# Centring layer 1's weights and bias once, in place of a row mean per output block

**Profiler page.** How to read it: one execution, slowest core, us unless ns; L and a number is a source line. 1 busy time by engine, 2 the same in 40 slices (tenths; PEclk the granted TensorE clock), 3 DMA queues, 4 the chain that set the end, 5 groups by cost and what they waited for, 6 DMA issues and landing times. The chain is left out here.

```text
span 3148.2 us, 17626 instructions
## 1 busy us (share of the span) xinstructions
PE 460.7 (15%) x3241; PEld 419.2 (13%) x3241; DVE 2329.0 (74%) x4677; ACT 185.8 (6%) x313; POOL 2261.4 (72%) x2225
## 2 busy tenths in 40 slices
PE   1100000000001002300000130200000003554555
PEld 1000000000001002300000130200000003454444
DVE  9887988898797558865878866795737415777778
ACT  0000000000000011001010000200100000111111
POOL 7777777777767677477475777777777777777770
PEclk9999999999999996655555565655555556676767
DMA  1223232222492242367343224003111034555553
GB/s 34 24 24 51 30 30 24 31 25 24 54 32 26 46 126 47 79 101 145 104 130 116 52 35 97 26 22 83 55 40 54 25 74 112 139 140 138 147 128 89
DMA packets 370989, 216.88 MB, mean 69 GB/s; under 512 B 257938, under 2 KB 329016, under 8 KB 370872
## 3 DMA queue, kind: packets, MB, share of 16 engines
q0 software_dynamic: 73968, 74.33, 14.0%
q1 hardware_dynamic: 206334, 76.90, 12.8%
q10 hardware_dynamic: 90570, 64.49, 8.8%
HBM read 130.49 MB, written 92.41 MB: 71 GB/s over the span
## 5 line engine op out<-in xcount | busy, mean ns | idle before, releaser
L979 POOL DMA_INDIRECT arena<-in_x_dram,arena x784 | 800.6, 1021 | 262.6 <-issue 256.3
L1174 POOL DMA_INDIRECT arena<-x_d,arena x392 | 412.7, 1053 | 126.6 <-issue 126.6
L1003 POOL DMA_INDIRECT arena<-rec_d,e_idx x341 | 347.9, 1020 | 103.9 <-issue 103.3
L1044 POOL DMA_INDIRECT x_d<-arena x325 | 321.9, 990 | 101.8 <-issue 101.5
L1017 POOL DMA_INDIRECT arena<-hist_d,arena x199 | 202.6, 1018 | 115.9 <-issue 59.1
L1509 PE MATMUL ps_all<-arena 128*128 128x128 f32 x1176 | 229.8, 382 | 166.4 <-DVEq L2785 166.4
L1509 PEld LDWEIGHTS ps_all<-arena 128*128 128x128 f32 x1176 | 220.5, 292 | 177.8 <-issue 167.9
L1384 PE MATMUL ps_all<-ident,arena 128*128 128x128 f32 x236 | 63.7, 432 | 828.1 <-DVEq L1591 828.1
L1943 DVE TENSOR_TENSOR ps_all<-arena,ps_all 128x640 f32<-128x640 f32 (+4 forms) x160 | 73.8, 513 | 115.7 <-DMA arena<-hist_d,arena 113.3
L1384 PEld LDWEIGHTS ps_all<-ident,arena 128*128 128x128 f32 x236 | 43.3, 218 | 847.6 <-DVEq L1591 847.6
L1011 POOL DMA_INDIRECT arena<-rec_d,arena x100 | 102.2, 1022 | 58.5 <-issue 30.2
(11 more groups left out here) (434 smaller groups left out, 2120.3 us busy)
## 6 DMA issues: line engine op xcount, KB each, us to landing
x_d<-arena ACTq DMA_DIRECT2D x48, 520.0 KB, 3.0
arena<-x_d SPq DMA_DIRECT2D x48, 520.0 KB
arena<-in_x_dram,arena POOLq DMA_INDIRECT x784
rec_d<-arena ACTq DMA_DIRECT2D x14, 896.0 KB, 10.8
arena<-in_x_dram ACTq DMA_DIRECT2D x48, 256.0 KB
out_dram<-arena ACTq DMA_DIRECT2D x48, 256.0 KB, 2.5
hist_d<-arena SPq DMA_DIRECT2D x9, 1120.0 KB, 9.7
arena<-m_d SPq DMA_DIRECT2D x196, 51.0 KB
```

The costliest lines, as they stand in the source:

```text
L979: nc.gpsimd.indirect_dma_start(hidden[h][:, c, a * C:(a + 1) * C], None, x, bass.IndirectOffsetOnAxis(ap=gx[:, a, g * GC + c:g * GC + c + ...
L1003: nc.gpsimd.indirect_dma_start(rec[:, REC_AT[k] + c, :], None, rec_d, bass.IndirectOffsetOnAxis(ap=e_idx[:, at:at + 1], axis=0), bounds_ch ...
L1044: nc.gpsimd.indirect_dma_start(x1_d[0:N], bass.IndirectOffsetOnAxis(ap=rec[:, c, 66:67].bitcast(I32), axis=0), rec[:, c, 0:XW], None, boun ...
L1174: nc.gpsimd.indirect_dma_start(got[h][:, c, :], None, x1_d[0:N], bass.IndirectOffsetOnAxis(ap=src_g[:, at:at + 1], axis=0), bounds_check=N ...
```

**Starting point.**

| what | us |
|---|---|
| median of 3 runs (lowest to highest: 3142.99 to 3146.95) | 3143.45 |
| profiled execution, its own time | 3150.28 |
| span of its profile | 3148.2 |
| VectorE (DVE) busy | 2329.0 (74%) |
| GpSimd (POOL) busy | 2261.4 (72%) |
| TensorE matmuls (PE) busy | 460.7 (15%) |
| ScalarE (ACT) busy | 185.8 (6%) |

**Computes.**

```python
msg = (feat * out_deg ** -0.5)[src] + edgeFeat
agg = segment_sum(msg, dst)
rst = (agg @ weight) * in_deg ** -0.5 + bias
x = _layernorm(x + rst, axis=-1)

def _layernorm(x, axis=-1, eps=1e-05):
    m = jnp.mean(x, axis=axis, keepdims=True)
    v = jnp.var(x, axis=axis, keepdims=True)
    return (x - m) / jnp.sqrt(v + eps)
```

**Modification.** In place of a sum, a mean and a subtraction for the rows of every layer-1 block, the mean over the 32 output features is subtracted once from the bias and from each row of the weights, after they are loaded. A row's mean is linear in them, so what is added to a zero-mean layer-0 row has a mean of zero as well. The signal that a block is centred now follows the add. A slower path for inputs that do not fit the fast one, which does not run on these inputs, gets the centring of its own table.

```diff
             v.wait_ge(s_weights, 80)
+            for tile, sums, n in ((bias_b[:], small[:, 5:6], 1), (wblk[:], small[:, 8:12], P // C)):
+                rows = tile.rearrange("p (k f) -> p k f", f=C)
+                step(V.tensor_reduce(sums, rows, AX.X, ALU.add))
+                step(V.tensor_scalar(sums, sums, 1.0 / C, None, ALU.mult))
+                step(V.tensor_tensor(rows, rows, sums.unsqueeze(2).to_broadcast([P, n, C]), ALU.subtract))
...
                 step(V.tensor_tensor(u["y"], ps_sum[n % 3].rearrange("p (r f) -> p r f", f=C), u["x"][:, :, 0:C], ALU.add))
                 v.sem_inc(s_added, 1)
-                step(V.tensor_reduce(u["sum"], u["y"], AX.X, ALU.add))
-                step(V.tensor_scalar(u["mean"], u["sum"], 1.0 / C, None, ALU.mult))
-                V.tensor_tensor(u["y"], u["y"], bc(u["mean"]), ALU.subtract).then_inc(s_centred, 1)
+                v.sem_inc(s_centred, 1)
```

More of the change, by code:

```diff
@@ L2717, in _ @@
                                           bias_b[0:GP].unsqueeze(1).to_broadcast([GP, GR, C]), ALU.add))
+                    gstep(V.tensor_reduce(g_w[0:GP, 0:GR], g_wide[0:GP, :, 0:C], AX.X, ALU.add))
+                    gstep(V.tensor_scalar(g_w[0:GP, 0:GR], g_w[0:GP, 0:GR], 1.0 / C, None, ALU.mult))
+                    gstep(V.tensor_tensor(g_wide[0:GP, :, 0:C], g_wide[0:GP, :, 0:C],
+                                          g_w[0:GP, 0:GR].unsqueeze(2).to_broadcast([GP, GR, C]), ALU.subtract))
                     transfer()
```

**Outcome.** The edit hardly moved the run time (-0.32%).

| | us |
|---|---|
| before, median of 8 runs (3142.99 to 3147.96) | 3144.84 |
| after, median of 8 runs (3131.98 to 3137.08) | 3136.49 |
| ratio after / before, 95% interval | 0.9968 (0.9959 to 0.9977) |
| before, second set, median of 24 runs | 3142.64 |
| after, second set, median of 7 runs | 3132.27 |

The kernel became 8 to 10 us faster. The two profiles lie 13.2 us apart, more than the medians do: the profiled execution of before (3150.28 us) was slower than all its timed runs, so the whole spans are a poor measure here, and stretches within layer 1 are compared instead.

What follows compares the result with a forecast made beforehand. VectorE was taken to set the pace after the third-last group's gathers land; eight blocks times 1.65 us, 13 us, less 1.5 us for six operations, net about 12 us, gave 3131.5 us, range 3125 to 3138 us.

Steps and rivals of the forecast that it cites:

- Most of the removed work only lengthens waits: Layer 1's gather stage: most of about 79 us taken from VectorE in 49 blocks only lengthens its waits for gathers.
- Which eight blocks count: After the third-last group's gathers land: eight blocks, 3 + 2 + 3, pass their saving on; the others lose it to waits.
- twelve blocks: Blocks remaining after the third-last group's gathers land at 3029.6 us; VectorE was said to set their pace.
- 1.65 us per block: Saving per late layer-1 block: three removed operations and their step waits, 1.53 us, plus the wait after the add.
- The sum: Layer 1's end: eight blocks times 1.65 us, 13 us, less 1.5 us for six short operations, net about 12 us.
- The stretches in between are of fixed length: Between the eight saving places, where VectorE waits for TensorE or the last store: no change in length was counted.
- 1.5 us for the six operations that centre weights and bias once: One-time cost, estimated from similar operations of 0.17 to 0.69 us, charged where VectorE was said to be nearly full.
- Crowded gathers: Earlier loads and stores lengthen the pitch of 392 gathers by 0.04 us, costing 16 us, ending at 3148 us; slower 0.02.

Runs made afterwards that it cites:

- second set: The full change, unaltered, run again beside the three partial kernels on one chip, against before: 3132.27 us (7 runs), ratio 0.9972 (0.9960 to 0.9983).

**Why the prediction was right, and where its sizes were off.**

**Main cause of the outcome.** The kernel became faster by about 0.3% because eight of 49 blocks, after the third-last group of gathers has landed (at about 3026 us in the trace of after), run at VectorE's pace, and each became about 1.4 us shorter. With the three operations left out in these eight blocks alone the kernel took 0.9970 of the time before; with them left out in all 49 blocks, 0.9972 on the same chip; with them kept in these eight and left out in the other 41, 1.0007 (0.9998 to 1.0016).

**Most of the removed work only lengthens waits: held.** VectorE lost 78.7 us of work in the blocks, and its wait for gathers rose from 132.4 to 168.5 us, that for TensorE ahead of the message rows from 32.0 to 54.0 us.

**Which eight blocks count: held.** The prediction took the gain for lost in front of the message rows of the last three groups, beside the last store, and just before the last add, where VectorE next waits for TensorE or a DMA, and for passed on at eight other places. In the trace of after these waits took up the gain: those in front of the message rows grew from 1.39, 2.13 and 1.14 to 3.41, 4.12 and 2.57 us, the one beside the last store from 0.47 to 2.46 us, the one before the last add from 0.63 to 2.03 us. The count behind it has a slip: the prediction speaks of twelve blocks, names five losses, and still keeps eight. The eight is right because thirteen adds lie in that part, of blocks 36 to 48.

**1.65 us per block: too large.** The sum took 1.53 us, which the three operations and the waits between them fill, and added the wait after the add, 0.12 us. But that wait stays: the code still waits for the add to end before it signals, and the sum of squares comes behind that. It is even longer than before: 3116.61 to 3117.53, 0.92 us from the add's start to the next operation's, against 0.84 us before. A block gave 2.37 - 0.92 = 1.45 us, and the eight places together 11.4 us in the trace of after and 11.7 us with only eight blocks changed, in place of 8 * 1.65 = 13.2 us.

**The stretches in between are of fixed length: only roughly.** The sum gave no term to the stretches in which VectorE waits, as if they kept their length. The four that TensorE or the last store set took 40.69 us before and 42.15 us after, which took back 1.46 us of the gain; in a second execution of the same kernel they took 38.81 us, and its eight places gave 10.4 us. The two executions of the changed kernel thus shortened the part from block 37 to the end by 9.9 and 12.3 us. This, more than the term per block, is why one trace can't settle a gain of this size.

**1.5 us for the six operations that centre weights and bias once: their length was right, their place on the path was not.** The prediction charged them in full because VectorE was said to be nearly full there. They took 1.54 us at 1077 us, but VectorE is busy for only 73% of the stage that follows, up to 1960 us, and the last GpSimd gather beside that stage started at 1958.6 us in both traces. With the weights centred and every block left as it was the kernel took 0.9999 (0.9990 to 1.0008) of before.

**The sum.** 13.2 - 1.5 = 12 us was forecast; the medians moved by 8.4 us (3144.84 to 3136.49) and by 10.4 us (3142.64 to 3132.27). The measured 3136.49 us lies inside the range of 3125 to 3138 us, towards its slow end, and the likeliest time, 3131.5 us, was 5 us too low. The term per block was 1.8 us too large in all and the 1.5 us wasn't paid, so two misses nearly cancelled, and that the net of 12 us lies so near the 11.4 us of the eight places is luck. The rest is no term of the sum and stays open in part: the four stretches changed by +1.46 us in one execution and by -1.88 us in the other, and the two medians of the changed kernel lie 4.2 us apart.

**Crowded gathers: did not happen.** The way to the other side was a longer pitch of the 392 gathers. Their work and gaps took 412.7 + 126.6 us before and 411.6 + 124.8 us after. The opposite, gathers freed by a lighter VectorE, did not happen either: the gather stage up to block 37 lasted 502.1 us in after and 502.2 us with all the operations kept. By the port rule of the Trainium skill ("SBUF — State Buffer", section "Who interferes with whom") the removed `tensor_scalar` might have held GpSimd up; these runs show no such time from any of the three removed operations.

**What to carry to other kernels.**

When work goes from an engine that is busy on average but waits in turn for another, count the places where its time reaches the end: here 8 of 49, named from the waits in one timeline. At each place take as the saving the distance between the starts of the neighbours that remain, and keep every wait that the code left in place still makes. Then test the count with two kernels, one that makes the change only in the places that should matter and one that makes it everywhere else.

**What the runs showed of the hardware.**

TensorE's granted clock, at a full level of 2.4 GHz and a lower one of 1.2 GHz, differs between executions of one kernel at the same place. In the stretch from block 41 to 42 the clock was granted at a mean of 0.71 in after and 1.00 in the second execution of the same kernel. The timelines of TensorE there, after first, then the second execution:

```profile
3065.47 5.46 PE L1509 MATMUL ps_all<-arena 128*128 128x128 f32 x24 [3.05 <-DVEq L2794]
3070.73 1.51 PE L1497 MATMUL ps_all<-wblk,arena 128*128 128x128 f32 x8
```

```profile
3061.18 2.92 PE L1509 MATMUL ps_all<-arena 128*128 128x128 f32 x24 [3.09 <-DVEq L2794]
3063.93 1.06 PE L1497 MATMUL ps_all<-wblk,arena 128*128 128x128 f32 x8
```

The 24 matmuls took 5.46 us and 2.92 us, after nearly the same idle time (3.05 and 3.09 us), and the stretch 11.68 us and 8.72 us. Before and the kernel with only eight blocks changed had 5.32 and 5.46 us there. What raised the clock in the one execution is open.

The shorter blocks and the higher clock went together. In the three traces in which the eight blocks leave the operations out, 5 of the 36 sets of 24 matmuls for blocks 37 to 48 took 2.92 us, at a granted clock of 1.00; in the three in which they keep them, none of 36 did, and the shortest took 4.30 us. Ahead of four of the five TensorE had been idle for 0.92 to 1.33 us, ahead of the fifth for 3.09 us. That the shorter blocks raised the clock is not shown by this.

On VectorE a wait for the operation before costs some time of its own. In before a product of 0.69 us whose end is awaited held the next operation for 0.72 us (3066.94 to 3067.66), and the subtraction of 0.69 us that nobody on VectorE awaits held the next for only 0.61 us (3128.64 to 3129.25):

```profile
3066.94 0.69 DVE L2744 TENSOR_TENSOR arena<-arena 128x512 f32<-128x512 f32 x1
3067.66 0.69 DVE L2747 TENSOR_TENSOR arena<-arena 128x512 f32<-128x512 f32 x1
```

The awaited add of 0.69 us, which reads TensorE's sums and has signals behind it, held the next for 0.84 us in before and 0.92 us in after. How much of that the signals take is open.
